# VectorE's order in the first stage, and the experts' 35 tiles written as one straight pipeline

## What was changed

In the first stage VectorE normalizes tile s-1 ahead of the sum of squares of tile s; the layer norm of tile 1 comes before the statistics of tile 2, the clearing of `VV` comes first, and ScalarE runs one small activation before its first real one. In the experts' stage the loop is gone: tiles, half tiles and semaphore counts run from 0 to 34 and 0 to 69 through the whole stage, in the order that a round had inside.

```diff
@@ keys_and_projections
+                a.wait_ge(id_loaded, 16)
+                a.activation(warmed[:], ident[:, 0:1], ACT.Identity)
                 a.wait_ge(cols_loaded, 16)
...
                 v.memset(C[:], 0.0).then_inc(cleared, 1)
+                v.memset(VV[:], 0.0).then_inc(frame, 1)
                 tile_stats(0)
...
                 norm(0)
+                norm(1)
                 tile_stats(2)
-                norm(1)
                 tile_stats(3)
                 norm(2)
                 tile_stats(4)
-                v.memset(VV[:], 0.0).then_inc(frame, 1)
                 v.wait_ge(frame, 1)
                 for s in range(NT + 2):
                     if s + 5 < NT:
                         tile_stats(s + 5)
                     if s + 3 < NT:
                         norm(s + 3)
+                    if 0 < s <= NT:
+                        normalize(s - 1)
                     if s < NT:
                         sum_squares(s)
-                    if 0 < s <= NT:
-                        normalize(s - 1)
@@ experts
     S = 7
-    U = 2 * S
+    U = 2 * NTS
...
-                with pe.Fori(0, NP) as i:
-                    groups = [None] * S
...
-                    turn_x(0)
-                    gate_up(0)
-                    turn_x(1)
-                    for u in range(U):
-                        if u + 1 < U:
-                            gate_up(u + 1)
-                        if u % 2 == 0 and u >= 2 and u // 2 + 1 < S:
-                            turn_x(u // 2 + 1)
-                        turn_h(u)
-                        if u:
-                            down(u - 1)
-                    down(U - 1)
+                turn_x(0)
+                gate_up(0)
+                turn_x(1)
+                for u in range(U):
+                    if u + 1 < U:
+                        gate_up(u + 1)
+                    if u % 2 == 0 and u >= 2 and u // 2 + 1 < NTS:
+                        turn_x(u // 2 + 1)
+                    turn_h(u)
+                    if u:
+                        down(u - 1)
+                down(U - 1)
...
```

More of the change, by code:

```diff
@@ L147, in keys_and_projections @@
         st = sb("st", [P, 2, 6])
+        warmed = sb("warmed", [P, 1])
         mv = sb("mv", [P, R, 2])
@@ L1155, in sem @@
             return sems.take("s4_" + name)
-        def sig(name, per, unit=1, ahead=1):
-            return Signal(sem(name), per, unit, ahead)
         ident, GRP, OFF = c["ident"], c["group"], c["group"][32:64, :]
@@ L1172, in experts @@
         O = [es.enter_context(nc.psum_tensor(f"s4_O{k}", [P, 512], F32)) for k in range(2)]
[L1174 to L1185, removed]
+        loaded = [sem(f"loaded{s}") for s in range(S)]
+        x_turned = sem("x_turned")
+        xt_ready = sem("xt_ready")
+        gu_done = sem("gu_done")
+        silu_done = sem("silu_done")
+        h_ready = sem("h_ready")
+        h_turned = sem("h_turned")
+        ht_ready = sem("ht_ready")
+        down_done = sem("down_done")
+        y_ready = sem("y_ready")
+        stored = [sem(f"stored{s}") for s in range(S)]
         with nc.Block() as block:
@@ L1189, in _ @@
             def _(sp):
-                for s in range(S):
[L1191 to L1213, removed]
+                def load(t):
+                    rows = bass.ds(sp.value_load(OFF[0:1, t:t + 1], min_val=0, max_val=ROWS - P), P)
+                    sp.dma_start(X[:, t % S, :], scratch["regions"][rows, :]).then_inc(loaded[t % S], 16)
@@ L1215, in _ @@
+                for t in range(S):
+                    load(t)
+                for t in range(NTS):
+                    if t + S < NTS:
+                        sp.wait_ge(h_ready, 2 * t + 2)
+                        load(t + S)
+                    sp.wait_ge(y_ready, t + 1)
+                    sp.dma_start(scratch["ys"][t * P:(t + 1) * P, :], Y[:, t % S, :]).then_inc(stored[t % S], 16)
+                for s in range(S):
+                    sp.wait_ge(stored[s], NTS // S * 16)
             @block.tensor
@@ L1216, in _ @@
             def _(pe):
-                for q in (x_turned, gu_done, h_turned, down_done):
-                    q.start(pe)
-                pe.wait_ge(c["experts_loaded"], 16 * (EXPERTS + MGROUPS))
-                with pe.Fori(0, NP) as i:
-                    groups = [None] * S
[L1223 to L1277, removed]
-                    turn_x(0)
-                    gate_up(0)
-                    turn_x(1)
-                    for u in range(U):
-                        if u + 1 < U:
-                            gate_up(u + 1)
-                        if u % 2 == 0 and u >= 2 and u // 2 + 1 < S:
-                            turn_x(u // 2 + 1)
-                        turn_h(u)
-                        if u:
-                            down(u - 1)
-                    down(U - 1)
@@ new lines, in _, with turn_x @@
+                groups = [None] * NTS
+                def turn_x(t):
+                    pe.wait_ge(loaded[t % S], 16 * (t // S + 1))
+                    if t > 1:
+                        pe.wait_ge(ht_ready, 2 * t - 2)
+                    for k in range(DC):
+                        ins = pe.transpose(T[min(t, 1)][:, k * P:(k + 1) * P], X[:, t % S, k * P:(k + 1) * P], ident[:])
+                    ins.then_inc(x_turned, 1)
+                    groups[t] = pe.value_load(GRP[0:1, t:t + 1], min_val=0, max_val=MGROUPS - 1)
@@ new lines, in gate_up @@
+                def gate_up(u):
+                    t, e = u // 2, u % 2
+                    if e == 0:
+                        pe.wait_ge(xt_ready, t + 1)
+                    if u > 1:
+                        pe.wait_ge(h_ready, u - 1)
+                    for k in range(DC):
+                        for n in range(2):
+                            ins = pe.matmul(A[u % 2][:, n, :], XT[:, t % 2, k, :],
+                                            GU[:, bass.ds(groups[t], 1), (e * DC + k) * 2 + n, :].rearrange("p a n -> p (a n)"),
+                                            start=(k == 0), stop=(k == DC - 1), skip_group_check=True)
+                    ins.then_inc(gu_done, 1)
@@ new lines, in turn_h @@
+                def turn_h(u):
+                    pe.wait_ge(h_ready, u + 1)
+                    if u < 2:
+                        pe.wait_ge(xt_ready, u + 1)
+                    elif u % 2 and u + 1 < U:
+                        pe.wait_ge(xt_ready, (u + 1) // 2 + 1)
+                    else:
+                        pe.wait_ge(ht_ready, u - 1)
+                    for k in range(FC):
+                        ins = pe.transpose(T[u % 2][:, k * P:(k + 1) * P], H[:, u % 2, k * P:(k + 1) * P], ident[:])
+                    ins.then_inc(h_turned, 1)
@@ new lines, in down @@
+                def down(u):
+                    t, e = u // 2, u % 2
+                    pe.wait_ge(ht_ready, u + 1)
+                    if e == 0 and t > 1:
+                        pe.wait_ge(y_ready, t - 1)
+                    for k in range(FC):
+                        ins = pe.matmul(O[t % 2][:, D:2 * D], HT[:, u % 2, k, :],
+                                        DN[:, bass.ds(groups[t], 1), e * FC + k, :].rearrange("p a n -> p (a n)"),
+                                        start=(e == 0 and k == 0), stop=(e == 1 and k == FC - 1), skip_group_check=True)
+                    if e == 1:
+                        ins.then_inc(down_done, 1)
@@ L1292, in _, with x_out @@
             @block.scalar
             def _(a):
[L1294 to L1299, removed]
-                    x_out(0)
-                    x_out(1)
[L1303 to L1307, removed]
+                def x_out(t):
+                    a.wait_ge(x_turned, t + 1)
+                    a.copy(XT[:, t % 2, :, :].rearrange("p a b -> p (a b)"), T[min(t, 1)][:, 0:D]).then_inc(xt_ready, 1)
@@ L1309, in _ @@
+                x_out(0)
+                x_out(1)
+                for u in range(U):
+                    a.wait_ge(gu_done, u + 1)
+                    a.activation(SG[:, u % 2, :], A[u % 2][:, 0, :], ACT.Silu).then_inc(silu_done, 1)
+                    if u % 2 and u > 1 and u + 1 < U:
+                        x_out((u + 1) // 2)
             @block.vector
             def _(v):
-                for q in (h_ready, ht_ready, y_ready):
-                    q.start(v)
-                with v.Fori(0, NP) as i:
-                    def ht_out(u):
-                        v.wait_ge(h_turned.sem, h_turned.now(i, u))
-                        v.tensor_copy(HT[:, u % 2, :, :].rearrange("p a b -> p (a b)"), T[u % 2][:]).then_inc(ht_ready.sem, 1)
-                    def y_out(s):
-                        v.wait_ge(down_done.sem, down_done.now(i, s))
-                        v.wait_ge(stored[s].sem, stored[s].prev(i, 0))
-                        v.tensor_copy(Y[:, s, :], O[s % 2][:, D:2 * D]).then_inc(y_ready.sem, 1)
-                    for u in range(U):
-                        s, e = u // 2, u % 2
```

(24 more changed lines are left out.)

## What the kernel has to compute

```python
# layer 0, attention over a context of 154 rows and the tokens themselves
ln = layernorm(latents, ln_l_g, ln_l_b)
q  = ln @ Wq.T
kv = concatenate([layernorm(ctx) @ Wkv.T, ln @ Wlkv.T], axis=1)
qn = rmsnorm(q, qn_g) * SCALE          # per head of 64
kn = rmsnorm(k, kn_g)
...
# layer 0, experts: 4 groups of 2; each token goes to its best group
gate = silu(einsum('td,edf->tef', xf, gate_w))
up   = einsum('td,edf->tef', xf, up_w)
out  = einsum('te,tef,efd->td', w, gate * up, down_w)
```

## Where the time went without the edit

| | us |
|---|---|
| time, median of 3 (3048.6 to 3052.45) | 3051.93 |
| the profiled execution, its own time | 3054.24 |
| its span | 3052.4 |
| TensorE busy (share of the span) | 2902.0 (95%) |
| VectorE busy | 1750.9 (57%) |
| ScalarE busy | 1471.0 (48%) |
| GpSimd busy | 703.6 (23%) |
| TensorE busy in 80 to 120 us (first stage), of 40 | 36.86 |
| TensorE busy in 836 to 917 us (experts), of 81 | 79.28 |

### Its profile

How to read it: one execution, slowest core, us unless ns; L and a number is a source line. 1 busy time by engine, 2 the same in 40 slices (tenths; PEclk the granted TensorE clock), 3 DMA queues, 4 the chain that set the end, 5 groups by cost and what they waited for, 6 DMA issues and landing times. The chain is left out here.

```text
span 3052.4 us, 52391 instructions
## 1 busy us (share of the span) xinstructions
PE 2902.0 (95%) x18140; PEld 1912.7 (63%) x18141; DVE 1750.9 (57%) x4996; ACT 1471.0 (48%) x4052; POOL 703.6 (23%) x896
## 2 busy tenths in 40 slices
PE   8979999996999997999969999999999999999997
PEld 4547777774656654777746666565666656566664
DVE  5546666664222224777757465673756647475664
ACT  5546666663111113666636456363644636364562
POOL 5511112211000003333213122230322213132221
PEclk9989999997999998999989999999999999999999
DMA  4473323231000002111030111201111020111102
GB/s 131 125 255 81 102 57 105 61 119 34 23 21 24 21 15 59 34 41 42 19 100 20 52 35 32 68 10 49 37 46 54 16 72 10 42 58 52 33 12 75
DMA packets 154213, 170.98 MB, mean 56 GB/s; under 512 B 34081, under 2 KB 142933, under 8 KB 149749
## 3 DMA queue, kind: packets, MB, share of 16 engines
q1 hardware_dynamic: 149173, 149.38, 16.7%
q0 software_dynamic: 4800, 18.49, 1.8%
HBM read 104.72 MB, written 54.71 MB: 52 GB/s over the span
## 5 line engine op out<-in xcount | busy, mean ns | idle before, releaser
L2098 POOL TENSOR_TENSOR s_rn<-s_ssm,s_mhalf 128x16 f32<-128x16 f32 x66 | 191.6, 2903 | 381.8 <-DVE s_ssm L2630 381.8
L2722 DVE CUSTOM_DVE_ANT_0 s_SBE<-s_SC,s_mask,s_rn 128x256 f32<-128x256 f32 (+1 forms) x512 | 208.0, 461 | 119.5 <-ACT s_SBE L2482 81.3
L1688 ACT ACTIVATE s_E<-s_SC,s_mn 128x154 f32<-128x154 f32 x512 | 194.5, 392 | 141.0 <-DVE s_mn L1735 141.0
L1246 PE MATMUL s_A<-gate_up,s_XT 128*128 x560 | 254.7, 598 | 2.9 <-ACT s_XT L1299 2.9
L2482 ACT ACTIVATE s_SBE<-s_SBE,s_nm 128x256 f32<-128x256 f32 (+1 forms) x512 | 247.4, 492 | 16.0 <-DVE s_nm L2722 16.0
L2169 PE MATMUL s_QK<-s_wqkv,s_XTA 128*128 128x512 f32 x528 | 251.6, 605 | 1.5 <-DMA s_wqkv<-in_wqkv 1.5
L943 ACT ACTIVATE s_E<-s_E,s_pm 128x1178 f32<-128x1178 f32 x128 | 162.4, 1270 | 46.3 <-DVE s_pm L1069 46.3
L1305 ACT ACTIVATE s_SG<-s_A 128x512 f32<-128x512 f32 x70 | 41.8, 597 | 296.2 <-PE s_A L1246 296.1
L838 PE MATMUL s_T<-ident,s_E 128*128 128x128 f32 (+1 forms) x1280 | 178.3, 278 | 1.5 <-ACT s_E L943 1.1
L1316 DVE COPY s_HT<-s_T 128x512 f32<-128x512 f32 x70 | 48.4, 692 | 222.8 <-PE s_T L1261 222.8
L2297 PE MATMUL s_QK<-s_HN,s_w 128*128 128x512 f32 x384 | 175.9, 594 | 0.3
(11 more groups left out here) (321 smaller groups left out, 6447.6 us busy)
## 6 DMA issues: line engine op xcount, KB each, us to landing
scratch_regions<-s_zero SPq DMA_DIRECT2D x32, 516.0 KB, 6.0
s_w<-in_w SPq DMA_DIRECT2D x9, 1368.0 KB
s_wqkv<-in_wqkv SPq DMA_DIRECT2D x8, 1536.0 KB, 7.3
s_X<-in_x SPq DMA_DIRECT2D x64, 128.0 KB, 2.7
gate_up<-in_gate_up SPq DMA_DIRECT2D x8, 1024.0 KB, 19.1
scratch_x<-s_X SPq DMA_DIRECT2D x64, 128.0 KB, 2.1
s_wo<-in_wo SPq DMA_DIRECT2D x9, 512.0 KB, 7.4
s_X<-scratch_regions SPq DMA_DIRECT2D x35, 129.0 KB, 2.1
```

The lines of the kernel that those rows point to most:

```text
L1246: ins = pe.matmul(A[u % 2][:, n, :], XT[:, s % 2, k, :], GU[:, bass.ds(groups[s], 1), (e * DC + k) * 2 + n, :].rearrange("p a n -> p (a n) ...
L1688: a.activation(E[:, g % 2, k, i * NCTX:(i + 1) * NCTX], SC[g % 2][:, k, i * NCTX:(i + 1) * NCTX], ACT.Exp, scale=-1.0, bias=mn[:, g % 2, 2 ...
L2098: gp.tensor_tensor(rn[:, n % 2, :, :].rearrange("p h a -> p (h a)"), ssm[:], mhalf[:], ALU.pow).then_inc(rn_ready.sem, 1)
L2722: ins = v.tensor_tensor_reduce(SM[:, g % 2, h, skip:], SC[:, h % 2 * 512 + h // 2 * 2 * P + skip:h % 2 * 512 + (h // 2 + 1) * 2 * P], mask ...
```

## A guess before measuring

TensorE was taken to set the pace in both stages, waiting for a buffer in the first and nearly always busy in the experts', save at seams. 3052 - 13 (first stage) - 9 (seams) = 3030 us, range 3020 to 3040.

## On the chip

Run time went down by 0.85%.

| | before | after |
|---|---|---|
| time, median, us | 3051.47 | 3026.35 |
| lowest to highest, us | 3048.6 to 3053.79 | 3023.55 to 3028.01 |
| ratio, with its 95% interval | | 0.9915 (0.9905 to 0.9924) |
| span of the profiled execution, us | 3052.4 | 3026.2 |

What follows compares the result with a forecast made beforehand.

Steps and rivals of the forecast that it cites:

- First stage waits for the buffer that VectorE frees late; exchange frees it: First stage: query-key product waits for the buffer VectorE frees only after the next sum; loop 4.2 us, recorded wait 13.7 us.
- Such a step needs about 3.5 us of TensorE, and the loop left over GpSimd takes 3.4, so 0.6 to 0.7 us are gained in each of about 18 steps, 11 to 13 us: First stage, about 18 of 32 steps without large context product: each shrinks by 0.6 to 0.7 us, 11 to 13 us.
- The start gives 1 to 2 us: Start of first stage: earlier normalization of tile 1, table load and clearing give 1 to 2 us more.
- A seam between two rounds of the experts' loop costs 2.2 us, four times, 9 us: Experts' stage: four half tiles take 25.04 us across a seam, need about 22.8; 2.2 us at four seams, 9 us.
- Straight code's fetching of its instructions hides: Experts' stage: straight code has the same work inside a tile, and its fetching should hide at this pace; no cost.
- The way to the other side: First stage: VectorE behind GpSimd's power delays sum and next step, 0.6 us on all 32 steps; about 3062 us; slower 0.03.

## Review

### Why the prediction came out within its range, and which terms were off

The main cause of the measured 25.1 us is a buffer held too long. VectorE normalized a tile only after it had summed the next one, and TensorE waited 13.7 us in all for the buffer that this frees. With those two lines exchanged and nothing else, the kernel took 3037.62 us in place of 3051.92, and the wait fell to 2.3 us. With the old order and a third buffer it took 3034.15 us in place of 3052.01, and the wait was 0.0. The second cause is the empty pipeline at four seams of the experts' loop: the straight code alone gave 9.65 us.

- *First stage waits for the buffer that VectorE frees late; exchange frees it.* Right in mechanism. Plain steps, which carry no large context product, fell from 4.26 to 3.24 us.
- *Such a step needs about 3.5 us of TensorE, and the loop left over GpSimd takes 3.4, so 0.6 to 0.7 us are gained in each of about 18 steps, 11 to 13 us.* This term was mis-sized in both factors. TensorE needs 3.24 us, as its four groups of matmuls show where they stand without a gap (1.72 + 0.86 + 0.22 + 0.44, with a third buffer). The loop over power, normalization and sum closes within 3.24 us too, as the product of the next step never waited for it there. So such a step gained 0.94 to 1.03 us, but only 14 of the steps behind the fourth product did. Three more that took 4.26 to 4.27 us hold small transpositions of the context, and took 4.18 to 4.19 after, as TensorE's own work in them is about 4.1. That 18 steps of 0.65 us (11.7) and 14 of about 0.98 (13.7) come out near each other is luck: one factor was too large and the other too small. From the fourth to the last product the stage took 136.4 us before (24.75 to 161.13) and 121.8 after (21.45 to 143.26): 14.6 us, above the 11 to 13.
- *The start gives 1 to 2 us.* Not contradicted, and not settled by the times: with the new start alone the kernel took 3050.66 us against 3051.92, ratio 0.9986 to 1.0005. In the traces the fourth product comes 3.3 us earlier after the whole change (24.75 to 21.45) and 2.9 us earlier with the start alone, but part of that is the clock of one execution. In the trace of the kernel before, TensorE stood idle for 2.72 us at about 16 to 19 us, was then granted half of its clock from 19 to 22 us, and the step that followed took 5.86 us. With the straight experts alone, which leave the first stage as it was, it stood idle for 2.03 us at that place, the clock stayed whole, the step took 4.26 us, and the fourth product came at 23.50 us. Against this trace the start alone gains 1.7 us (23.50 to 21.84). The Trainium skill, "TensorE: Matmul & The Clock Gate", section "Loop structure matters more than you think", says that the loop nest decides whether matmuls stay warm, and that with a long wait for a DMA between them they run cold. Of the traces of this one loop nest the one with 2.72 us of waiting, here for VectorE, agrees, and the one with 2.03 us shows no cold matmul behind the wait. That the new start keeps the clock whole in each execution is not shown, as one execution of each kernel was traced.
- *A seam between two rounds of the experts' loop costs 2.2 us, four times, 9 us.* Right in size: 8.3 us from the stage's first to its last gate-up product, 9.65 us by the times of the straight code alone. It is the pipeline's emptying and nothing of the loop: straight code that empties its pipeline after every seven tiles took 25.04 us over a seam, exactly as the loop did, where straight code without the emptying takes 22.84.
- *Straight code's fetching of its instructions hides.* Right here: half tiles of the experts take 5.60 and 5.82 us in both kernels.
- *The way to the other side: VectorE, in order, stuck behind GpSimd's power, and the kernel slower by it.* The wait came, 20.9 us of it in place of 0.4, and cost nothing, as TensorE's wait fell to 1.2 us.

In sum 13 + 9 = 22 us were forecast and 25.1 measured. By the times of the parts alone the first stage gave 14.3 + 1.3 = 15.6 us where 13 were put down, and the experts 9.65 where 9 were.

### What to carry to other kernels

Where a producer waits for a buffer, look at what else the freeing engine does, in order, ahead of freeing it: the same wait is ended by moving the freeing work forward or by one more buffer, and either is worth having only down to the producer's own time for a step, here 3.24 us. A loop around a pipeline costs its emptying and filling once for each round; read it as the distance of like instructions across the seam less the same distance inside, here 25.04 - 22.84 us. A new long wait on an engine with slack is no cost as long as the pacing engine's wait doesn't grow.

### What the runs showed that was not expected

In the kernel before, a gap of 2.72 us on TensorE ahead of the third query-key product was followed by 3 us at a granted clock of 0.50. With the order alone exchanged the gap was 2.33 us, and the clock over 19 to 22 us was 0.57. After the whole change the gap was 1.20 us, and the clock stayed whole. But it stayed whole too, behind a gap of 2.03 us, in the kernel with the straight experts alone, and up to there that kernel is the kernel before. So the same code showed both, and two traces can differ by 1.25 us at this place without any change to it; a gain read there needs a second trace beside it.

A table load of ScalarE took 1.28 us in every trace. The Trainium skill, "ScalarE: Activation LUTs", section "What ACT_TABLE_LOAD costs", has about 1283 ns for the load, as here, and about 1380 ns of drain besides. At the first seam of the kernel before a load ran from 843.38 to 844.66 us between a copy that ended at 843.36 and an activation that started at 844.68, so no drain is seen there, and by the measurement the switch cost 1.3 us of ScalarE and none of the kernel's time.
